# Graph block: edge MLP output stored from ScalarE's queue, both parts in one transfer, with the edge loop's first loads issued earlier

### What does this kernel compute?

```python
h = edge_feats
for W in (W_mlp1, W_mlp2, W_mlp3):
    h = SILU_2MOM * jax.nn.silu(h @ W / jnp.sqrt(jnp.float32(W.shape[0])))
tpw = h @ W_mlp4 / jnp.sqrt(jnp.float32(W_mlp4.shape[0]))
w1, w2, w3, w4 = jnp.split(tpw, 4, axis=-1)
s0 = x0[sender]
s1 = x1[sender]
...
msg0 = jax.ops.segment_sum(m0, receiver, num_segments=num_nodes)
msg1 = jax.ops.segment_sum(m1, receiver, num_segments=num_nodes)
```

### What was edited?

The high and the low part of a pair lie in one tile, `h3_parts`, and two transfers (one for each half of the partitions) store both. ScalarE issues these six transfers of a turn, between its second and third layer of the turn that follows. VectorE waits for the landing itself. SyncE is no longer in the MLP: ahead of each load of MLP rows it waits for the landing of all stores. In the loop it issues a quarter's record ahead of the quarter's MLP rows. The counts that let GpSimd and SyncE take up their first gathers and records are given ahead of the MLP, and the tiles for records lie behind those of the MLP in memory.

```diff
-        edge_hidden = dram("edge_hidden", (J, 2, HID, XPAD))
+        edge_hidden = dram("edge_hidden", (2, J // 2, 2, HID, XPAD))
...
-            h3_hi = [sb_r(f"h3_hi{a}", [P, 2, 2 * P]) for a in range(PAIRS)]
-            h3_lo = [sb_r(f"h3_lo{a}", [P, 2, 2 * P]) for a in range(PAIRS)]
+            h3_parts = [sb_r(f"h3_parts{a}", [P, 2, 2, 2 * P]) for a in range(PAIRS)]
...
 # SyncE
-            for a in range(PAIRS):
-                sp.sem_inc(h3_out_free[a], 1)
-            hidden_cols = edge_hidden.rearrange("(q h) t c x -> t h c q x", q=2)
-            with sp.Fori(0, TURNS) as i:
-                for a in range(PAIRS):
-                    sp.wait_ge(h3_split[a], i + 2)
-                    for part, h3 in enumerate((h3_hi[a], h3_lo[a])):
-                        for h in range(2):
-                            sp.dma_start(hidden_cols[part, h, :, :, bass.ds(i * (2 * PAIRS * P) + 2 * a * P, 2 * P)],
-                                         h3[h * HID:(h + 1) * HID, :, :].bitcast(F32)).then_inc(h3_stored[a], 16)
-                for a in range(PAIRS):
-                    sp.wait_ge(h3_stored[a], i * 64 + 64)
-                    sp.sem_inc(h3_out_free[a], 1)
-
             def hidden_load(q, s, x):
+                for a in range(PAIRS):
+                    sp.wait_ge(h3_stored[a], 32 + TURNS * 32)
                 sp.wait_ge(weights_done, s * 4 + q + 1)
...
-            for a in range(PAIRS):
-                sp.wait_ge(h3_out_free[a], 1 + TURNS)
...
                         for q in (2 * c, 2 * c + 1):
+                            record_load(q, s, bass.ds(x0, P))
                             hidden_load(q, s, bass.ds(x0, P))
-                            record_load(q, s, bass.ds(x0, P))
...
 # ScalarE: layer_turn(layer, turn) is the body of the old loop for one layer
+            def hidden_store(turn):
+                for a in range(PAIRS):
+                    act.wait_ge(h3_split[a], turn + 2)
+                    act.sem_inc(loop_entered, 1)
+                    for h in range(2):
+                        act.dma_start(hidden_cols[h, :, :, bass.ds(turn * (2 * PAIRS * P) + 2 * a * P, 2 * P)],
+                                      h3_parts[a][h * HID:(h + 1) * HID, :, :, :].rearrange("p q t x -> p (q t) x").bitcast(F32)).then_inc(h3_stored[a], 16)
+
+            for layer in range(3):
+                layer_turn(layer, 0)
+            with act.Fori(0, TURNS - 1) as i:
+                layer_turn(0, i + 1)
+                layer_turn(1, i + 1)
+                hidden_store(i)
+                layer_turn(2, i + 1)
+            hidden_store(TURNS - 1)
...
 # VectorE
             def split_hidden(a, turn, layers):
                 dve.wait_ge(silu_done[a], layers)
-                dve.wait_ge(h3_out_free[a], turn + 1)
+                dve.wait_ge(h3_stored[a], turn * 32 + 32)
...
+            dve.sem_inc(hot_low_ready, 8)
+            dve.sem_inc(products_done, 8)
             for a in range(PAIRS):
                 dve.sem_inc(h3_split[a], 1)
...
-            dve.sem_inc(hot_low_ready, 8)
-            dve.sem_inc(products_done, 8)
-            dve.wait_ge(weights_done, 9)
```

More of the change, by code:

```diff
@@ L228, in graph_block_kernel @@
         edge_space2 = Space(wide[:, OVERLAY:])
-        record = [edge_space2.take(2 * REC).rearrange("p (j k) -> p j k", j=2) for q in range(HALVES)]
         hot = [edge_space2.take(2 * GRAIN).rearrange("p (j n) -> p j n", j=2) for q in range(HALVES)]
@@ L233, in graph_block_kernel @@
         hot_step = [edge_space2.take(NT * STEPS).bitcast(BF16).rearrange("p (j a n) -> p j a n", j=2, a=NT) for q in range(HALVES)]
-        block_steps = [edge_space2.take(NT * STEPS).rearrange("p (a n) -> p a n", a=NT) for k in range(2)]
         msg_stage = [edge_space2.take(3 * MUL) for k in range(2)]
         adj_stage = [edge_space2.take(NT * STEPS).rearrange("p (a n) -> p a n", a=NT) for k in range(2)]
+        edge_space2.take(max(0, mlp_space.used - edge_space2.used))
+        record = [edge_space2.take(2 * REC).rearrange("p (j k) -> p j k", j=2) for q in range(HALVES)]
+        block_steps = [edge_space2.take(NT * STEPS).rearrange("p (a n) -> p a n", a=NT) for k in range(2)]
         edge_space3 = Space(big_b)
@@ L305, in graph_block_kernel @@
         h3_stored = [sem(f"h3_stored{a}") for a in range(PAIRS)]
-        h3_out_free = [sem(f"h3_out_free{a}") for a in range(PAIRS)]
         h3_split = [sem(f"h3_split{a}") for a in range(PAIRS)]
@@ L700, in _, with hidden_load @@
                          records.rearrange("p u j k -> p u (j k)")).then_inc(records_stored, 16)
-            for a in range(PAIRS):
-                sp.sem_inc(h3_out_free[a], 1)
-            hidden_cols = edge_hidden.rearrange("(q h) t c x -> t h c q x", q=2)
-            with sp.Fori(0, TURNS) as i:
+            def hidden_load(q, s, x):
                 for a in range(PAIRS):
-                    sp.wait_ge(h3_split[a], i + 2)
-                    for part, h3 in enumerate((h3_hi[a], h3_lo[a])):
-                        for h in range(2):
-                            sp.dma_start(hidden_cols[part, h, :, :, bass.ds(i * (2 * PAIRS * P) + 2 * a * P, 2 * P)],
-                                         h3[h * HID:(h + 1) * HID, :, :].bitcast(F32)).then_inc(h3_stored[a], 16)
-                for a in range(PAIRS):
-                    sp.wait_ge(h3_stored[a], i * 64 + 64)
-                    sp.sem_inc(h3_out_free[a], 1)
-            def hidden_load(q, s, x):
+                    sp.wait_ge(h3_stored[a], 32 + TURNS * 32)
                 sp.wait_ge(weights_done, s * 4 + q + 1)
@@ L719, in hidden_load @@
                 sp.dma_start(h3_slot[q][:, :, :].bitcast(F32),
-                             edge_hidden[q % 2 * 2:q % 2 * 2 + 2, :, :, x].rearrange("j t c x -> (t c) j x"))\
+                             edge_hidden[:, q % 2, :, :, x].rearrange("h t c x -> (t c) h x"))\
                     .then_inc(half_loaded[q], 16)
@@ L751, in _ @@
             for q in range(2):
+                record_load(q, s, slice(0, P))
                 hidden_load(q, s, slice(0, P))
-                record_load(q, s, slice(0, P))
             sp.wait_ge(padding_ready, 4)
@@ L1068, in _ @@
                 act.sem_inc(silu_done[a], 3)
-            with act.Fori(0, TURNS) as i:
-                for layer in range(3):
-                    for a in range(PAIRS):
[L1072 to L1079, removed]
+                act.sem_inc(h3_stored[a], 32)
@@ new lines, in _, with layer_turn @@
+            act.sem_inc(step_ready, 8)
+            def layer_turn(layer, turn):
+                for a in range(PAIRS):
+                    act.wait_ge(layer_done[a], turn * 3 + layer + 4)
+                    dst = h_slot[a][:, :]
+                    src = psum[:, 2 * a + 1, :]
+                    if layer == 2:
+                        act.wait_ge(h3_split[a], turn + 1)
+                        dst = h3_out[a]
+                    scale = R ** -0.5 if layer == 0 else SILU_2MOM * HID ** -0.5
+                    nc.scalar.activation(dst, src, ACT.Silu, scale=scale).then_inc(silu_done[a], 1)
@@ new lines, in _ @@
+            hidden_cols = edge_hidden.rearrange("h q t c x -> h c (q t) x")
+            def hidden_store(turn):
[5 more added lines that the diff above has]
+                                      h3_parts[a][h * HID:(h + 1) * HID, :, :, :].rearrange("p q t x -> p (q t) x").bitcast(F32)).then_inc(h3_stored[a], 16)
@@ L1082, in _ @@
+            for layer in range(3):
[6 more added lines that the diff above has]
+            hidden_store(TURNS - 1)
             act.wait_ge(span_ready, 1)
-            for a in range(PAIRS):
-                act.wait_ge(h3_split[a], 1 + TURNS)
-            act.sem_inc(step_ready, 8)
             act.sem_inc(msg_flushed, 2)
@@ L1461, in split_hidden @@
                 dve.wait_ge(silu_done[a], layers)
-                dve.wait_ge(h3_out_free[a], turn + 1)
+                dve.wait_ge(h3_stored[a], turn * 32 + 32)
                 out_pair = h3_out[a].rearrange("p (q x) -> p q x", q=2)
-                settle_turn(nc.vector.tensor_copy(h3_hi[a][:, :, :], out_pair), a, turn)
-                nc.vector.tensor_tensor(h3_lo[a][:, :, :], out_pair, h3_hi[a][:, :, :].bitcast(F32), ALU.subtract)\
+                settle_turn(nc.vector.tensor_copy(h3_parts[a][:, :, 0, :], out_pair), a, turn)
+                nc.vector.tensor_tensor(h3_parts[a][:, :, 1, :], out_pair, h3_parts[a][:, :, 0, :].bitcast(F32), ALU.subtract)\
                     .then_inc(h3_split[a], 1)
```

### What did one profiled run look like?

The page is one execution under the profiler, slowest core; times in us unless marked ns, Lnnn a source line. Parts: engine busy times, 40 slices in busy tenths (PEclk is TensorE's granted clock), DMA queues, the critical chain, the costliest instruction groups (busy, mean ns, idle before and its releaser), DMA issues.

```text
span 2540.1 us, 45579 instructions
## 1 busy us (share of the span) xinstructions
PE 2262.4 (89%) x13150; PEld 1590.3 (63%) x13151; DVE 1349.9 (53%) x2914; ACT 1036.4 (41%) x2352; POOL 627.6 (25%) x773
## 2 busy tenths in 40 slices
PE   6999948888888888895999999999789999979998
PEld 4444424544445554683888888888565474548886
DVE  3223327888888888534555555555530025183444
ACT  2006522333333333222777777777432102334443
POOL 3001127777777777303000000000300000000000
PEclk9998869999999999875999999999899999989999
DMA  8605566767777677827343043003420010120000
GB/s 218 166 8 123 142 160 180 193 186 198 194 195 201 191 201 192 295 80 275 142 163 150 17 158 147 17 25 149 149 114 1 13 67 0 59 74 1 17 9 16
DMA packets 209556, 310.18 MB, mean 122 GB/s; under 512 B 56919, under 2 KB 144661, under 8 KB 204968
## 3 DMA queue, kind: packets, MB, share of 16 engines
q1 hardware_dynamic: 161862, 177.56, 22.3%
q0 software_dynamic: 39600, 125.00, 17.4%
q10 hardware_dynamic: 8034, 6.84, 0.8%
HBM read 247.09 MB, written 63.55 MB: 122 GB/s over the span
## 4 chain that ended last, share of the span: by engine, by line
PE 61%; issue 11%; DVE 7%; DMA 5%; SPq 4%; POOL 3%; another core or an unknown queue 3%; ACT 3%; ACTq 1%; DVEq 1%; POOLq 1%
PE psum L2170 12%; PE psum L2299 5%; PE psum L2214 4%; PE psum L2332 4%; SPq L710 4%; PE psum L2160 3%; PE psum L2161 3%; PE psum L2162 3%; PE psum L2243 3%; PE psum L2232 3%; PE psum L1918 3%; PE psum L2206 3%; PE psum L2022 2%; POOL xn_T L929 2%
## 5 line engine op out<-in xcount | busy, mean ns | idle before, releaser
L929 POOL DMA_INDIRECT xn_T<-sender_table,wide x372 | 379.8, 1021 | 161.3 <-issue 86.1
L2022 PE MATMUL psum<-big_b,wide 128*32 128x256 f32 (+2 forms) x3680 | 285.0, 397 | 5.4 <-POOL wide L953 5.1
L2170 PEld LDWEIGHTS psum<-xn_T,big_b 128*128 128x128 f32 x2048 | 261.9, 191 | 21.2 <-issue 3.2
L1989 PE MATMUL psum<-w_hi,h_slot 128*128 128x512 f32 x372 | 169.3, 455 | 114.0 <-DVE big_b L1523 58.7
L2170 PE MATMUL psum<-xn_T,big_b 128*128 128x128 f32 x2048 | 265.1, 275 | 0.0
L2022 PEld LDWEIGHTS psum<-big_b,wide 128*32 128x32 f32 x3680 | 173.2, 111 | 136.2 <-issue 64.9
L1115 ACT ACTIVATE wide<-psum 128x384 f32<-128x384 f32 x45 | 22.1, 491 | 422.0 <-PE psum L2033 263.4
L1682 DVE TENSOR_TENSOR w_lo<-wide,w_hi 128x512 fp32r<-128x512 f32 x184 | 127.4, 692 | 120.1 <-ACT w_hi L1206 116.0
L2160 PE MATMUL psum<-w_hi,hid_hi 128*128 128x512 f32 x368 | 175.4, 477 | 13.2 <-DVE w_lo L1682 7.2
L1521 DVE TENSOR_TENSOR big_b<-psum,xn_T 128x512 f32<-128x512 f32 x184 | 127.0, 690 | 110.5 <-DMA xn_T<-sender_table,wide 90.3
L1989 PEld LDWEIGHTS psum<-w_hi,h_slot 128*128 128x128 f32 x372 | 72.0, 194 | 168.2 <-issue 136.9
(11 more groups left out here) (390 smaller groups left out, 4162.1 us busy)
## 6 DMA issues: line engine op xcount, KB each, us to landing
big_a<-in_L_ffn_W SPq DMA_DIRECT2D x12, 2048.0 KB, 13.8
big_b<-in_L_ffn_W SPq DMA_DIRECT2D x12, 2048.0 KB, 13.6
h_slot<-edge_hidden SPq DMA_DIRECT2D x186, 128.0 KB
wide<-in_L_ffn_W SPq DMA_DIRECT2D x8, 2048.0 KB, 23.6
edge_hidden<-h_hi SPq DMA_DIRECT2D x84, 128.0 KB
edge_hidden<-h_lo SPq DMA_DIRECT2D x84, 128.0 KB
tokens_sorted<-zeros SPq DMA_DIRECT2D x2, 3712.0 KB, 26.9
adj_dram<-big_a SPq DMA_DIRECT2D x1, 6400.0 KB, 27.7
```

Source lines behind the costliest of these rows:

```text
L929: nc.gpsimd.indirect_dma_start(out=sent[q][:, j, :], out_offset=None, in_=sender_table, in_offset=bass.IndirectOffsetOnAxis(ap=indices[j], ...
L1989: nc.tensor.matmul(tile_w[q % 2][:, j, :], h3_slot[q][:, j, :], w4_hi[:, :], start=True, stop=False)
L2022: nc.tensor.matmul(msg_psum[k].rearrange("p (c u) -> p c u", u=MUL)[bands[g], cols, :], hot_y[q][:, j, y, :], p[:, of, :], start=False, st ...
L2170: last = nc.tensor.matmul(psum[:, f % UP_BANKS, 0:P], ew1[a][:, c, f * P:f * P + P], tile_T[:, c, :], start=(c == 0), stop=(c == C - 1))
```

### How long did it take before?

| | before |
|---|---|
| time, median of 3 runs (range) | 2556.16 us (2550.06 to 2561.49) |
| profiled execution | 2541.64 us, span 2540.1 us |
| busy in the span: TensorE, VectorE, ScalarE, GpSimd | 89%, 53%, 41%, 25% |
| first and last issue of a store of MLP rows (L710) | 199.8 and 358.3 us |
| from 246.60 to 258.20 us (11.60): TensorE, ScalarE, VectorE busy, granted clock | 11.26, 7.56, 4.23 us, 0.89 |
| one split on VectorE: L1464, L1465 (medians) | 420, 692 ns |
| one SiLU, one table load on ScalarE, from 235 to 340 us (means) | 597, 1283 ns |

### Faster or slower?

Run time went up by 2.8%.

The changed kernel took 2628.94 us in the median (2625.26 to 2631.16, 4 runs), beside 2555.65 us for the kernel before (2550.06 to 2561.49, 4 runs). The ratio is 1.0285, with a 95% interval of 1.0259 to 1.0311: slower by 2.9%. The profiled executions have spans of 2628.4 and 2540.1 us, 88.3 us apart. That is 15 us more than the medians, because the profiled execution of before was itself 14 us under its median. One execution of the kernel with the order alone put back took 4494.40 us where its other four took 2627.59 to 2632.24; it stands in no ratio.

The account below looks back on a forecast made before the run. The store queue was taken to pace the MLP, TensorE close behind. A 25 us MLP loss less 22 us gained behind it made about +3 us, called no change: 2558 us predicted, range 2530 to 2588.

Parts of the forecast that it names:

- a loss of 25 us in the MLP: MLP, 13 turns: ScalarE's issues cost 1.4 to 2.9 us a turn, 18 to 38 us in all, taken as 25.
- a gain of 22 us behind it: From last SiLU to the loop's first products: 16.6 us less to the first matmul, some 5 less waiting for a gather.
- the size of a turn: MLP turn with ScalarE issuing: 10.98 - 1.1 + 4.6 = 14.5 us, or some 13 at a higher clock, against 11.6.
- 1.1 of the third layer under the issues: MLP turn: about 1.1 us, the first pair's product, disappears under ScalarE's issues.
- 4.6 of issues: MLP turn: six issues between ScalarE's second and third layer add 4.6 us, if each costs what it cost SyncE.
- the 10.98: MLP turn before the store queue held anything back, 10.98 us, taken as the base of the changed turn.
- a higher clock: MLP turn: some 13 us in place of 14.5 where the granted clock is higher.
- the condition that the forecast set for a clearly slower end: MLP: if a doubled transfer's issue takes ScalarE 1.1 us or more, 6.6 us a turn, the time is 2585 us.
- The stretch behind the MLP: Last SiLU to first matmul takes 10.7 us, not 27.3; some 5 of the products' 7.4 us lag also go.
- Removing the store queue's own wait: MLP: worth at most some 0.6 us a turn, 8 us over 13 turns, as TensorE is close behind.
- The order in the loop: Edge loop: order of record and rows should change little, since both are loaded quarters ahead.

### Why was the prediction wrong?

**What happened.** The change made the kernel 73 us slower (2555.65 to 2628.94 us), and the main cause is that ScalarE issues the six stores of a turn inside the MLP's chain. With the same stores issued by SyncE, and all else as changed, the kernel took 2538.93 us, 90 us less, and a turn of the MLP 11.3 us in place of 18.1.

**The forecast's direction.** It set a loss of 25 us in the MLP against a gain of 22 us behind it and called the time unchanged, at 2558 us. The measured loss in the MLP was 86.8 us, and the time lay outside the range of 2530 to 2588 us.

**The step that failed: the size of a turn.** The mechanism was named rightly: six issues stand between ScalarE's second and third layer, TensorE has only its third layer to do meanwhile, and the transposes of the next turn wait. But the turn was put at 13 to 14.5 us: 10.98 us for a turn of before that no store held back, less 1.1 of the third layer under the issues, plus 4.6 of issues. It measured 18.1, which is 3.6 over the upper figure. The term that failed is the 10.98. It was carried over as it had been in a dense stretch, and its front, from a third-layer SiLU to the end of the next first layer, did not stay as it was: 3.9 us before (196.97 to 200.88), 7.7 after (265.18 to 272.90). These 3.8 us are more than the whole miss, and two things are in them:

- The clock, 2.6 us. TensorE now waits 3.7 us in each turn, and behind the wait the first layer ran at the lower of its two levels (1.2 and 2.4 GHz): 5.41 us at a granted clock of 0.50, for products that took 2.78 at 1.00. The forecast allowed only for a higher clock, which lowered its figure.
- Work now done one after the other, 1.2 us. Before, only the last pair's transposes stood between the last third-layer SiLU and the first layer, 1.1 us behind that SiLU's start. Now all three SiLUs stand behind the issues, the transposes of all three pairs follow them, and the first layer comes 2.3 us behind the first SiLU's start.

The rest of the turn came out near the forecast, 10.4 us where its terms leave 10.6, but by luck, as two errors cancel. The third layer left the chain as a whole: of 7.06 us for the second and third layer 4.8 stayed on average, so 2.3 went in place of 1.1. And from the end of the second layer's products to the third-layer SiLU, ScalarE needed 5.6 us on average where 4.6 had been put. The six issues alone held it for 5.1 us. One took a median of 626 ns for 256 KB, with register work around it; SyncE had needed 602 to 603 ns for 128 KB. A merged transfer is thus nearly half price per byte, and the condition that the forecast set for a clearly slower end, an issue of 1.1 us or more, was not met.

How the 6.8 us between 18.1 and 11.3 divide can be estimated from the rows. At the upper level the first layer takes 2.78 us and the second 2.7 (half of the 5.36 for second and third layer, in a turn with SyncE's issues at a granted clock of 1.00). After the change they took 5.42 and 4.76 on average, so 4.7 of the 18.1 us were the lower level. With SyncE's issues the turn at 1.00 took 9.3 us, so 2.0 of its average of 11.3 us were. By this estimate some 2.7 of the 6.8 us are the clock's and 4.1 the order's: the issues in the chain and the transposes behind them, less the third layer that they hide. A part of the clock's share is shown by a run: with 16 matmuls of zeros in TensorE's wait, the granted clock over a turn rose from 0.70 to 0.80, the turn fell from 18.1 to 16.7 us and the time to 2615.23. The second layer still ran at 0.51 there, in the turn looked at.

The Trainium skill describes the pattern on the page "TensorE: Matmul & The Clock Gate", section "HAM oscillation — how this bites in real kernels": in a loop whose every short burst follows a wait, each burst starts cold again, at the lower clock. This case's trace agrees for the first layer: in ten turns it stood behind a wait of about 3.7 us and took 5.41 to 5.42 us. The wait is not the whole of it, as with SyncE's issues, where TensorE waited for ScalarE at most 0.3 us at a time, most turns still had a granted clock of 0.73 to 0.84.

The same skill says on the page "DMA: Bandwidth & Descriptors", section "Issuing engines are not separate DMA queues", that issuing on several engines only saves the sequencer's time to initiate a transfer, "which is usually small relative to the DMA itself". One issue was small here too, 0.63 us beside 3.6 from issue to landing. But six in a row held ScalarE for 5.1 us, no turn's chain went through a landing, and moving the issues to another engine was worth 90 us.

**The stretch behind the MLP: right in its sum.** It was to lose 27.3 - 10.7 = 16.6 us up to the loop's first matmul, and about 5 more because the first gathers are done by then. The last SiLU now lies 10.7 us ahead of the first matmul, and the first product comes 2.1 us behind it instead of 7.4: 21.9 us in all, where 22 were forecast. That the 10.7 agrees to the tenth is luck, since its terms were off both ways: the first issue came 0.3 us behind the last SiLU and not after a whole split of 1.1, issues and landing took 7.8 in place of 7.2, and from there to the matmul were 2.6 in place of 2.4. The rows put the gain down to the part that issues the first record and gathers early and leaves out the wait behind the last turn; no run takes that part out alone. Most of it survives when the stores go back to SyncE: there 10.8 us lie between the last SiLU (345.2 us) and the first matmul (356.0 us), but 5.2 more to the first product, so 18.7 of the 21.9 us stay.

**Removing the store queue's own wait: right.** It was put at no more than 0.6 us a turn, as TensorE was close behind. With the merged stores on SyncE a turn takes 11.3 us over ten turns, and before it took 11.6. Over the whole MLP, from first to last SiLU, not even that is clear: 159.2 us with SyncE's issues and 158.5 before.

**The order in the loop: right, though the traces first seemed to say otherwise.** The profiled loop was 21.3 us longer after the change, with 79 us of TensorE's waits for MLP rows in place of 28. Yet with the order alone put back the kernel took 2627.59 to 2632.24 us (ratio to before 1.0273, against 1.0285 for the whole change), and with it put back beside SyncE's stores 2534.66 us against 2538.93, inside both intervals. The waits for rows were replaced by waits for VectorE's products.

**What stays open.** The first product of the loop lies 64.9 us later in the profiles and the medians lie 73 us apart. The remaining 8 us are no more than single executions differ by, and no run isolates them. The division of the 6.8 us a turn into order and clock is an estimate; no run shows a turn with ScalarE's issues at the upper level throughout. No run puts the issues at another place in ScalarE's order either, so it is not shown that ScalarE could not issue them without loss. And no run takes out the new layout of the stored rows and records alone. With it the loop took 669.9 to 681.3 us in four profiled executions, and 660.0 in the one of before, but as far as single executions can be set beside medians, these leave little room for such a cost: with SyncE's issues, without and with the order put back, the first product comes 17.7 and 18.5 us earlier than before, and the medians are 21 and 25 us lower.

### What carries over to other kernels?

A transfer's issue is work of the engine that issues it, in that engine's order: before moving issues from an idle queue to a busy engine, put them into the chain of that engine's loop, between the wait before and the release after, and not into its busy share (ScalarE was 39% busy here and still set the pace). When such a chain makes TensorE wait in every turn, don't carry its times over from a dense stretch: cost the work right behind the wait with rows of the trace at the lower clock, and ask what used to run beside the work that now stands in line. And where an engine waits less for one thing, look at what it waits for instead before calling the first wait a cost.

### What was not expected of the hardware?

- One issue of a store took 626 ns on ScalarE and 602 to 610 ns on SyncE, for 256 KB as for 128 KB (602 to 603 ns): its price followed the number of transfers, not their bytes.
- With TensorE busy nearly all the time (10.66 of 11.00 us in a turn with SyncE's issues) the granted clock was still 0.84, and turns ended 9.3 to 12.6 us apart with the same work, mostly by how much of the second and third layer fell on the lower level (5.36 to 8.33 us).
- Before, ScalarE loaded its table in every turn, 14 loads of 1283 ns; in the changed kernel, whose first turn stands ahead of the loop, there is one load in all. With SyncE's issues a turn gained only 0.3 us in all, so these loads had mostly lain in ScalarE's idle time.
